# A recommendation tower: two more tables by one-hot matmul, fewer gathers, weight sums from SBUF

### Which function is being tuned?

```python
e = jnp.stack([tbl_0[ids[:, 0]], ..., tbl_25[ids[:, 25]]], axis=1)    # 512 samples, 26 tables, 128 wide
combined = jnp.concatenate([dense[:, None, :], e], axis=1)            # 27 features
interactions = jnp.einsum('bfd,bgd->bfg', combined, combined)
z = jnp.concatenate([dense, interactions[:, iu, ju]], axis=1)         # iu, ju: pairs f < g, 351 of them
h = jnp.concatenate([z, dense], axis=1)                               # 607 wide
h = jnp.maximum(h @ W_top1 + b_top1, 0.0)                             # 607 x 512
h = jnp.maximum(h @ W_top2 + b_top2, 0.0)                             # 512 x 256
y = h @ W_top3                                                        # 256 x 1
```

### Which lines change?

Tables 5 and 9 (1,250 rows each, 10 parts) join the hot ones: 13 tables, 18 steps and 114 parts instead of 11, 14 and 94. The 13 gathered tables need 52 gathers: the pass over a whole tile has one gather instead of three, the passes over 32 samples three as before. Eleven passes instead of nine are turned early, inside steps of eight parts only. The load of ids waits for exactly the steps of the table whose buffer it takes. VectorE adds the second weights straight from SBUF. Two small loads move from ScalarE's queue to SyncE's. For the last tile the bias of layer 2 comes in by a matmul with a row of ones, and the last turn is a transpose instead of a matmul.

```diff
 PAIR_PARTS = 4
-HOT = (0, 2, 3, 1, 7, 13, 16, 19, 21, 23, 25)
-HOT_PARTS = (10, 10, 10, 8, 8, 8, 8, 8, 8, 8, 8)
-
-STEPS = ((0, 8, 2), (0, 0, 8), (1, 8, 2), (1, 0, 8), (2, 8, 2), (2, 0, 8)) + tuple((n, 0, 8) for n in range(3, len(HOT)))
+HOT = (0, 2, 3, 5, 9, 1, 7, 13, 16, 19, 21, 23, 25)
+HOT_PARTS = (10, 10, 10, 10, 10, 8, 8, 8, 8, 8, 8, 8, 8)
+
+STEPS = tuple(step for n, parts in enumerate(HOT_PARTS) for step in ((n, 8, 2), (n, 0, 8)) if parts == 10 or step[1] == 0)
...
 PASSES = 1 + UNITS_PER_TILE
-GATHERS = PASSES * GROUPS
-
-TURN_EARLY = {5 + p: p for p in range(9)}
+GATHERS = SINGLE + UNITS_PER_TILE * GROUPS
+
+TURN_EARLY = {n: p for p, n in enumerate([n for n, step in enumerate(STEPS) if n >= 5 and step[2] == STEP_PARTS])}
...
     act_share = [i for i, (n, c) in enumerate(hot_list) if c == 5]
-    assert GROUPS == SINGLE == 3 and hidden1 == 512 and 1 + n_hot + len(GATHERED) == FEATURES
+    assert GROUPS == 3 and SINGLE > 0 and hidden1 == 512 and 1 + n_hot + len(GATHERED) == FEATURES
...
         hidden1_t = sbuf("hidden1_t", [P, n1, P])
-        biased2 = sbuf("biased2", [P, 2, hidden2])
+        biased2 = sbuf("biased2", [P, hidden2])
         weighed2 = sbuf("weighed2", [P, 2, hidden2])
+        ones = sbuf("ones", [1, P])
...
         w_summed, start_zeroed = sem("w_summed"), sem("start_zeroed")
-        w_banked = sem("w_banked")
+        ones_made = sem("ones_made")
...
         n_pair_loads, n_other_loads = 2, 4
-        slots = features_t[:, :, :].rearrange("p b s -> p s b")
...
             return features_t[:, first:first + size, slots_of]
+        def gathers_of(p):
+
+            return SINGLE if samples_of(p)[1] == P else GROUPS
+
             first, size = samples_of(p)
-            return turn_ps[:, p % 2, 0:P * GROUPS].rearrange("p (b s) -> p b s", b=size)
+            return turn_ps[:, p % 2, 0:P * gathers_of(p)].rearrange("p (b s) -> p b s", b=size)
...
         banks = [layer1_ps[:, :], layer2_ps[:, :], gram_ps[:, 0, quads // 2:, :].rearrange("p q c -> p (q c)")]
-        weight_banks = [layer1_ps[:, :], layer2_ps[:, :]]
...
             return n + 1 == n_steps or STEPS[n + 1][0] != STEPS[n][0]
+
+        def steps_through(table):
+            return len([at for at in STEPS if at[0] <= table])
...
                         if of >= ids_ring:
-                            sp.wait_ge(one_hot_dve, parts_made(n - ids_ring + 1, False))
-                            sp.wait_ge(one_hot_act, parts_made(n - ids_ring + 1, True))
+                            sp.wait_ge(one_hot_dve, parts_made(steps_through(of - ids_ring), False))
+                            sp.wait_ge(one_hot_act, parts_made(steps_through(of - ids_ring), True))
...
                 sp.dma_start(last_rows_sb[:, :, :], last_rows.broadcast_to([P, 2, hidden2])).then_inc(weights_in, 16)
+                sp.dma_start(b1_sb[:, :], columns).then_inc(weights_in, 16)
+                sp.dma_start(late_sb[:, :], late_rows).then_inc(weights_in, 16)
...
                             pool.wait_ge(turned, p - rows_ring - EARLY + 1)
-                        for m in range(GROUPS):
-                            at = h * GROUPS + m
+                        for m in range(gathers_of(p)):
+                            at = m if h == 0 else SINGLE + (h - 1) * GROUPS + m
...
                 act.dma_start(table_sb[:, 1, :], table_of(1)).then_inc(hot_in[1], 16)
-                act.dma_start(b1_sb[:, :], columns).then_inc(weights_in, 16)
-                act.dma_start(late_sb[:, :], late_rows).then_inc(weights_in, 16)
...
                         act.copy(features_t[:, first:end, 1 + of], hot_bank(of)[:, first:end]).then_inc(hot_placed, 1)
-
-                def bank_weights(parts):
-                    act.wait_ge(pair_weights_in, 16 * n_pair_loads)
-                    for i in parts:
-                        if i < 2:
-
-                            act.wait_ge(lo_made, len(banked))
-                        else:
-
-                            act.wait_ge(w_summed, i - 1)
-                        nc.scalar.activation(weight_banks[i % 2], w_again_sb[:, i, :], ACT.Copy).then_inc(w_banked, 1)
...
                         bank_high(n + 2)
-                    if n == n_steps - 1:
-                        bank_weights((0, 1))
                         place_pass(TURN_EARLY[n - 1])
-                    if n == n_steps - 1:
-                        bank_weights((2, 3))
                 place_pass(TURN_EARLY[n_steps - 1])
-                place_pass(pass_of(7))
...
                 pairs_of_act(1)
-                place_pass(PASSES * 2)
...
                 dve.wait_ge(dense_in, 16)
-                nc.vector.tensor_copy(slots[:, 0, :], dense_sb[:, :]).then_inc(dense_placed, 1)
+                nc.vector.tensor_copy(features_t[:, :, 0], dense_sb[:, :]).then_inc(dense_placed, 1)
+                dve.wait_ge(pair_weights_in, 16 * n_pair_loads)
                 for n in range(PAIR_PARTS):
-                    dve.wait_ge(w_banked, n + 1)
-                    nc.vector.tensor_tensor(w_pairs_sb[:, n, :], w_pairs_sb[:, n, :], weight_banks[n % 2], ALU.add).then_inc(w_summed, 1)
+                    nc.vector.tensor_tensor(w_pairs_sb[:, n, :], w_pairs_sb[:, n, :], w_again_sb[:, n, :], ALU.add).then_inc(w_summed, 1)
...
                     dve.wait_ge(layer2_done, t + 1)
-                    nc.vector.tensor_tensor(biased2[:, t % 2, :], layer2_at[t % 2], last_rows_sb[:, 0, :], ALU.add).then_inc(layer2_biased, 1)
-                    dve.wait_ge(layer2_biased, t + 1)
-                    nc.vector.scalar_tensor_tensor(weighed2[:, t % 2, :], biased2[:, t % 2, :], 0.0, last_rows_sb[:, 1, :], ALU.max, ALU.mult,
+                    biased = layer2_at[t % 2]
+                    if t < tiles - 1:
+                        nc.vector.tensor_tensor(biased2[:, :], layer2_at[t % 2], last_rows_sb[:, 0, :], ALU.add).then_inc(layer2_biased, 1)
+                        dve.wait_ge(layer2_biased, t + 1)
+                        biased = biased2[:, :]
+                    nc.vector.scalar_tensor_tensor(weighed2[:, t % 2, :], biased, 0.0, last_rows_sb[:, 1, :], ALU.max, ALU.mult,
                                                    accum_out=y_columns[:, t:t + 1]).then_inc(y_out, 1)
+                nc.vector.memset(ones[:, :], 1.0).then_inc(ones_made, 1)
...
                         pe.wait_ge(placed, p - 1)
-                    pe.wait_ge(rows_in[p], 16 * GROUPS)
+                    pe.wait_ge(rows_in[p], 16 * gathers_of(p))
                     wide = P // samples_of(p)[1]
-                    for m in range(GROUPS):
+                    for m in range(gathers_of(p)):
...
                         last = nc.tensor.matmul(layer2_at[t % 2], hidden1_t[:, i, :], w2_sb[:, i, :],
-                                                start=(i == 0), stop=(i == n1 - 1))
+                                                start=(i == 0 and t < tiles - 1), stop=(i == n1 - 1))
                     last.then_inc(layer2_done, 1)
+
+                def last_bias():
+
+                    pe.wait_ge(layer2_biased, tiles - 1)
+                    pe.wait_ge(weights_in, 16 * n_other_loads)
+                    pe.wait_ge(ones_made, 1)
+                    nc.tensor.matmul(layer2_at[(tiles - 1) % 2], ones[:, :], last_rows_sb[0:1, 0, :], start=True, stop=False)
...
                         last.then_inc(step_used, 1)
-                turn_pass(pass_of(7))
                 products(1)
-                turn_pass(PASSES * 2)
...
                     layer1_pairs(tiles - 1, m, last_layer1_at)
+                last_bias()
                 pe.wait_ge(y_out, tiles)
-                nc.tensor.matmul(y_rows_at, y_columns[:, :], ident[:, :], start=True, stop=True).then_inc(y_turned, 1)
+                nc.tensor.transpose(y_rows_at, y_columns[:, :], ident[:, :]).then_inc(y_turned, 1)
```

### What does the profiler show before the change?

The page is one execution under the profiler, slowest core; times in us unless marked ns, Lnnn a source line. Parts: engine busy times, 40 slices in busy tenths (PEclk is TensorE's granted clock), DMA queues, the critical chain, the costliest instruction groups (busy, mean ns, idle before and its releaser), DMA issues. The chain is left out here.

```text
span 136.6 us, 2572 instructions
## 1 busy us (share of the span) xinstructions
PE 108.0 (79%) x930; PEld 84.2 (62%) x930; DVE 87.8 (64%) x216; ACT 87.6 (64%) x184; POOL 64.2 (47%) x68
## 2 busy tenths in 40 slices
PE   5979882599413999989999533696999998798791
PEld 2358452278103588867776422585998996797680
DVE  3599873694003898999899700395829927799602
ACT  2697935970007999999996710395858968878230
POOL 2777787878745787677668777026000000000000
PEclk9999999559955599999999995559999999999999
DMA  4999959447720157999511132001100000000000
GB/s 97 271 368 359 338 124 356 154 77 271 242 62 23 40 136 238 293 417 371 201 38 41 48 81 68 24 0 38 26 5 19 0 8 18 0 5 0 0 0 1
DMA packets 7868, 16.59 MB, mean 121 GB/s; under 512 B 2156, under 2 KB 3568, under 8 KB 7600
## 3 DMA queue, kind: packets, MB, share of 16 engines
q1 hardware_dynamic: 5360, 11.84, 26.6%
q0 software_dynamic: 1920, 3.94, 9.8%
q10 hardware_dynamic: 576, 0.66, 1.8%
HBM read 16.43 MB, written 0.00 MB: 120 GB/s over the span
## 5 line engine op out<-in xcount | busy, mean ns | idle before, releaser
L325 POOL DMA_INDIRECT rows<-in_gathered_tables,row_at x60 | 63.3, 1056 | 30.3 <-issue 16.8
L697 PE MATMUL gram_ps<-one_hot,table_hi 128*128 128x512 f32 x94 | 41.4, 440 | 11.1 <-issue 7.2
L525 DVE TENSOR_SCALAR one_hot<-hot_ids_sb,row_ids 128x512 fp32r<-128x512 int32 x83 | 35.4, 480 | 14.2 <-remote 12.6
L699 PE MATMUL gram_ps<-one_hot,table_lo 128*128 128x512 f32 x94 | 39.4, 419 | 2.6 <-issue 2.6
L553 DVE COPY pairs<-gram_ps 27x128 f32<-27x128 f32 (+3 forms) x76 | 25.3, 333 | 17.1 <-remote 9.6
L697 PEld LDWEIGHTS gram_ps<-one_hot,table_hi 128*128 128x128 f32 x94 | 19.0, 202 | 21.9 <-issue 12.3
L448 ACT COPY pairs<-gram_ps 27x128 f32<-27x128 f32 (+3 forms) x68 | 22.7, 334 | 13.7 <-remote 8.6
L642 PE MATMUL gram_ps<-features_t 128*59 128x56 f32 x512 | 20.4, 233 | 9.4 <-issue 8.1
L642 PEld LDWEIGHTS gram_ps<-features_t 128*59 128x59 f32 x512 | 17.7, 146 | 12.6 <-issue 10.6
L398 ACT COPY features_t<-gram_ps 128x512 f32<-128x512 f32 (+2 forms) x12 | 12.2, 1028 | 17.3 <-remote 16.2
L699 PEld LDWEIGHTS gram_ps<-one_hot,table_lo 128*128 128x128 f32 x94 | 19.2, 204 | 5.4 <-issue 2.4
(11 more groups left out here) (41 smaller groups left out, 58.3 us busy)
## 6 DMA issues: line engine op xcount, KB each, us to landing
table_sb<-in_hot_tables SPq DMA_DIRECT2D x10, 512.0 KB
hot_ids_sb<-in_hot_ids SPq DMA_DIRECT2D x11, 256.0 KB
w_pairs_sb<-in_w_pairs SPq DMA_DIRECT2D x1, 1024.0 KB
w_again_sb<-in_w_again SPq DMA_DIRECT2D x1, 1024.0 KB
rows<-in_gathered_tables,row_at POOLq DMA_INDIRECT x60, 2.8
table_sb<-in_hot_tables ACTq DMA_DIRECT2D x1, 512.0 KB
w_sb<-in_w SPq DMA_DIRECT2D x1, 512.0 KB
table_sb<-in_hot_tables SPq DMA_DIRECT2D x2, 128.0 KB
```

The lines of the kernel that those rows point to most:

```text
L325: pool.indirect_dma_start(rows[:, p % rows_ring, m, :], None, gathered_tables, bass.IndirectOffsetOnAxis(ap=row_at[:, t, at:at + 1], axis= ...
L525: nc.vector.tensor_scalar(one_hot_at(i), hot_ids_sb[:, of % ids_ring, :], row_id(n, c), None, ALU.is_equal).then_inc(one_hot_dve, 1)
L697: nc.tensor.matmul(hot_bank(of), table_hi[:, n % 3, own], one_hot_at(i), start=(begins and c == 0), stop=False)
L699: last = nc.tensor.matmul(hot_bank(of), table_lo[:, n % 3, own], one_hot_at(i), start=False, stop=(ends and c == count - 1))
```

### What were the times without the change?

| | |
|---|---|
| time, median of 3 runs | 138.79 us (138.58 to 147.75) |
| profiled execution: its own time, its span | 138.44 us, 136.6 us |
| PE busy | 108.0 us (79%), 930 instructions |
| DVE busy | 87.8 us (64%) |
| ACT busy | 87.6 us (64%) |
| POOL busy | 64.2 us (47%), 60 gathers |

### What was expected?

Bound by the table stretch, with TensorE, VectorE and ScalarE nearly full, then products, pair copies and layers. 138.8 + 10.9 - 2.8 = 146.9 us; less 9 for the hole and 0.9 for the clock, 137.0 us, 8 in 10 between 131.5 and 147.5.

### Faster or slower?

Change in run time: +1.3%.

| | before | after |
|---|---|---|
| time, median | 138.63 us (10 runs, 137.90 to 147.75) | 141.11 us (10 runs, 139.27 to 142.41) |
| ratio | | 1.0126, 95% interval 1.0074 to 1.0179 |
| profiled execution: its own time, its span | 138.44 us, 136.6 us | 137.68 us, 135.8 us |

The kernel became 1.3% slower, 1.8 us by the ratio and 2.5 us by the medians; the forecast was 1.3% faster (137.0 for 138.8 us). The medians are of all runs, while every ratio compares only the faster of the two groups into which the executions of a kernel fall. The profiled execution of the changed kernel took 137.68 us, less than any of its ten timed runs, while that of before is like its median. So the two traces show where holes lie and how long they can be, but they don't add up to the difference of the medians; that has to come from the timed experiments.

What follows compares the result with a forecast made beforehand.

Steps and rivals of the forecast that it cites:

- The price of the parts: Table stretch: 20 more one-hot parts, two steps of eight at 4.36 us and two of two, add 10.9 us, all on the path.
- ScalarE's weight copies: Before the last table's copy: ScalarE no longer copies weights ahead of it, a wait behind 1.13 us of copies, -1.1 us.
- The side savings: Fewer turns in the last stretch, no weight copies on ScalarE, bias by matmul and a shorter last transpose: -2.8 us together.
- fewer turns behind the tables: Last stretch: two turn passes with their placing and two thirds of a third go out, about -1.2 us.
- at the end: End of the kernel: bias by matmul saves 0.43 us, the shorter last transpose 0.1 us.
- The hole behind the tables: First products after the tables, matmuls in bursts: goes if gathers beside them cause it, only three being left, -9 us.
- the clock: First products after the tables: the clock fell with the hole; without the hole about -0.9 us more.
- The rival: Hole belongs to TensorE's instruction stream, moves into the longer table stretch, nothing won back: 147 us; slower by over 2%, 0.36.

### Why was the prediction wrong?

**The main cause.** Without gathers the change costs 10.7 us, nearly all of it the 20 extra one-hot parts: with every gather left out the changed kernel took 123.81 us and the kernel before 113.07. What the gathers cost beside that fell from 25.6 us (138.63 - 113.07, 60 gathers) to 17.3 us (141.11 - 123.81, 52 gathers), which gives 8.3 us back. The two make +2.4 us, and the medians differ by 2.5. The kernels without gathers were timed in another session, in which the kernel before took 139.67 us; by the ratios to it the same terms are +11.0 and -9.2, and the whole is +1.8. The eight gathers are the cause of what came back: put back into the changed kernel, in parts of the buffer that nobody reads, they cost 7.5 us (148.65 against 141.11).

**The price of the parts: right to within a microsecond.** Said: +10.9 us, from 4.36 us for a step of eight parts, less 1.1 us in the same stretch for ScalarE's weight copies, so 9.8. The table stretch without gathers grew by 10.7 us, from 54.2 to 64.9. How much of the 0.9 belongs to either term is not told apart.

**The side savings: a failed step.** Said: -1.2 us for fewer turns behind the tables, -1.1 us for ScalarE's copies, -0.43 and -0.1 us at the end, -2.8 in all. Without gathers nothing of the savings behind the tables shows: 49.5 us after, 49.6 before. At the very end the last turn did fall, from 0.40 to 0.28 us, but the bias matmul put 0.62 us into the chain where VectorE's 0.43 us went out, and from the last layer 2 to the end it is 3.63 us instead of 3.39. Work was taken from engines, but the chain hardly became shorter. The net price without holes was therefore 10.7 us and not the 8.1 of the forecast (10.9 - 2.8). With the two tables back among the gathered and the small edits kept, the ratio to before was 0.991, so with gathers in the kernel the edits together were worth about 1.2 us; which of them gave it, and whether the earlier load of ids is part of it, was not tried.

**The hole behind the tables: the term that was furthest off.** Said: the stretch in which TensorE gets its first products only in bursts goes, as only three gathers are left there, -9 us and -0.9 for the clock. That gathers make this hole was right: with no gathers the 128 product matmuls that took 12.9 us take 4.2, with the clock in full. The size was not. Four gathers still lay beside them, and for as long as these lasted the matmuls, after a first burst of 47, came in bursts of four or five; the stretch fell to 8.1 us and not to 4, so -4.8 us. With gathers made later by a wait, so that seven lie there, the stretch is 12.6 us.

**What the forecast did not price.** Gathers make holes inside the table stretch as well, which the forecast carried over unchanged. In the traces that stretch is 15.7 us longer than without gathers before the change (69.9 against 54.2) and 9.5 after it (74.4 against 64.9). In the longest of these holes the end of a step is seen only 2 to 4 us after GpSimd has stopped: 5.3 us late in the changed kernel, 18.9 us late in the profiled execution with the eight gathers back. A shorter one ended while gathers went on. In all the gathers gave back 8.3 us by the medians (9.2 by the ratios) where the forecast had 9.9. That the total came so near is luck: by the traces the table stretch, where the forecast expected nothing, gave 6.2 us, and the hole behind it 4.8 us for the 9. The 2.6 us of missing side savings and the 1.6 us that the gathers gave back too little turn a forecast of -1.8 us into the measured +2.5.

**The rival.** Said: slower if the hole belongs to TensorE's place in its own instruction stream and moves into the tables. That is refuted: TensorE's stream, but for the semaphores that it waits on, runs without the holes when the gathers are left out, and with the same semaphores when they are replaced by plain loads of the same bytes (124.27 us). A late fetch of TensorE's instructions is no better: in the changed kernel's trace no instruction fetch lies between 34.1 and 46.5 us, and the longest hole is at 35.7 to 41.7.

**What causes the holes.** Shown: they need the indirect DMAs issued by GpSimd, and the cost hangs on when these are issued. No gathers, 123.81 us; plain loads by the same engine, to the same places, 124.27; all gathers, but made to wait for TensorE's signal, 137.5 us (ratio to before 0.985 against 1.013), with the longest hole in the table stretch 2.9 us instead of 6.0. Gathers in a row are not enough for a hole: in the changed kernel 13 of them ran from 48.35 to 66.95 us with pauses of 0.3 us and without one. The page "DMA: Bandwidth & Descriptors" of the Trainium skill, section "SWDGE vs HWDGE vs iDMA", says that GpSimd computes the descriptors in software for plain and for indirect DMAs alike. The plain loads did no harm, so that this is done in software is not by itself the cause. Open: by which path a gather delays TensorE's signals and instructions. Ten plain loads in a row took 6.35 us, one in 0.64 us, closer together than the gathers' 1.25, and made no hole; but in all they kept GpSimd less busy (26.5 instead of 50.3 us in the table stretch) and came in clumps, so the kind of the DMA and the time for which GpSimd works without a longer pause are not told apart. Open as well is which hole is longer in the timed runs of the changed kernel than in its trace, which took 3.4 us less than their median.

### What carries over to other kernels?

Price an indirect DMA by what it does to the other engines, not by whether its own engine is on the path: here GpSimd was busy for under half of the span (47% before, 43% after), and the gathers still cost 17 to 26 us of a kernel of 140. If several engines wake together with "remote" a few microseconds after TensorE's last matmul, look for gathers issued back to back; leaving them all out is one cheap run that shows the whole toll. Here the longest hole ended only after GpSimd had filled its ring of buffers, so a deep ring may let such a hole grow; a wait on the consumer's progress won 2.7%, but it moved gathers beside the first products, which took 12.6 us instead of 8.1.

### What did the runs show of the hardware?

- Beside gathers of 128 rows of 512 bytes, 0.94 us each with 0.30 us between them, the end of a step of TensorE was seen 5.3 us after the (modelled) end of its last matmul, and 18.9 us after it in one execution. Beside plain loads of the same bytes from the same engine no such delay stood in the trace.
- During such a stretch the product matmuls came in bursts about 0.7 us or a multiple of it apart.
- Eight gathers more in the changed kernel cost 7.5 us, 0.94 us each. The average over all is 0.33 us (17.3 / 52) to 0.43 us (25.6 / 60). The toll isn't proportional to their number.
- The clock follows the holes: 0.68 was granted over the first products before (half, 1.2 of 2.4 GHz, for part of the stretch), behind slices in which TensorE was busy for three to five tenths, 0.90 after the change, and 1.00 over the whole profiled execution without gathers.
